# Output banks of FFNs and attentions that hold the tokens from their first step on

## The edit

- The output banks of the gated FFNs and of both attentions are opened by a product with the identity (open_bank), and then filled with the tokens (seed): for an attention with x, for a gated FFN with 2x plus its bias, since the FFN is halved. The output products add onto this, and the first no longer starts the bank afresh. In the FFNs VectorE seeds after the first slice's product of gate and up; in the first attention VectorE seeds after its last maxima; in the second attention ScalarE seeds at head 1.
- At the end the residual is gone. Statistics are taken from the bank; those of all tiles but the last are aggregated before the last tile's. ScalarE copies the tokens from the bank to x (fetch_tokens), scaled by SHARE (0.5 after a gated FFN), and variance and mean are scaled alike. GpSimd no longer adds the bias in the gated FFNs.
- The warming products after these stages no longer wait for the new x.
- In the first attention the output products of steps 33 and 34 stand at 36 and 37, and the banks are opened at 33 and 34. Two of the four early weight pieces are split later. ScalarE fetches the queries ahead of the exponentials of the same step. The sync engine sends high maxima, then sums and outputs (send_out), then low maxima, then inverses; before it sent high and low maxima, inverses, then sums and outputs.

```diff
+    def open_bank(self, s, t):
+        every = self.identb[:].unsqueeze(1).broadcast_to([P, 512 // P, P])
+        return self.nc.tensor.matmul(self.ps[:, s.y_bank(t), :].rearrange("p (i n) -> p i n", n=P), self.identb[:],
+                                     every, start=True, stop=False)
+    def seed(self, copy, s, t):
+        return copy(self.ps[:, s.y_bank(t), :], s.x_out[:, t, :]).then_inc(s.x_new, 1)
+    def finish_within(self, dve, s, done):
+        following, last = s.next, s.tiles_out - 1
+        for t in range(s.tiles_out):
+            if t == last:
+                self.aggregate(dve, following, range(last))
+            done(t)
+            self.statistics(following, t, self.ps[:, s.y_bank(t), :])
+        self.aggregate(dve, following, range(last, last + 1))
+        self.inverse_deviation(dve, following, range(s.tiles_out))
+        self.normalise(dve, following, range(s.tiles_out))
+    def fetch_tokens(self, act, s, tiles):
+        for t in tiles:
+            act.wait_ge(s.next.norm.stat, t + 1 if t < s.tiles_out - 1 else 2 * s.tiles_out)
+            self.nc.scalar.mul(s.x_out[:, t, :], self.ps[:, s.y_bank(t), :], s.SHARE).then_inc(s.x_new, 1)
...
     def norm_warm(self, pe, s):
-        pe.wait_ge(s.prev.x_new, s.prev.x_new_total)
+        if not s.prev.WITHIN:
+            pe.wait_ge(s.prev.x_new, s.prev.x_new_total)
...
 class GatedFfn:
         for j in tiles:
+            if i == 0:
+                pe.wait_ge(self.x_new, j + 1)
             tok = slice(P * j, P * j + P)
             for a, h, w in ((0, pr.f_hh, pr.f_hi), (1, pr.f_hh, pr.f_lo), (2, pr.f_hl, pr.f_hi)):
                 last = self.nc.tensor.matmul(pr.ps[:, 4 + j, :], h[:, par, tok], w[buf][:, down],
-                                             start=(i == 0 and a == 0), stop=(i == IT - 1 and a == 2))
+                                             start=False, stop=(i == IT - 1 and a == 2))
...
+    def seed(self, dve, t):
+        pr = self.pr
+        dve.wait_ge(self.y, t + 1)
+        self.nc.vector.scalar_tensor_tensor(out=pr.ps[:, self.y_bank(t), :], in0=pr.x[:, t, :], scalar=1.0 / self.SHARE,
+                                            in1=self.hb[:], op0=ALU.mult, op1=ALU.add).then_inc(self.x_new, 1)
...
-        def residual(j):
-            dve.wait_ge(self.y, j + 1)
-            xm = pr.x[:, j, :]
-            return self.nc.vector.scalar_tensor_tensor(out=xm, in0=pr.ps[:, 4 + j, :], scalar=0.5, in1=xm,
-                                                       op0=ALU.mult, op1=ALU.add).then_inc(self.x_new, 1)
-        pr.finish(dve, self, residual)
+        pr.finish_within(dve, self, lambda t: dve.wait_ge(self.y, self.tiles_out + t + 1))
...
 class SmallHeads:
-    AHEAD_RESULTS = {33: ((0, 0), (0, 1)), 34: ((0, 2), (0, 3))}
+    OPEN_STEPS = {33: (0, 1, 2), 34: (3,)}
+    AHEAD_RESULTS = {36: ((0, 0), (0, 1)), 37: ((0, 2), (0, 3))}
...
+            if n in self.TAKE_STEPS:
+                self.fetch(act, self.TAKE_STEPS[n])
             if m >= 0:
                 self.exponentials(act, m)
-            if n in self.TAKE_STEPS:
-                self.fetch(act, self.TAKE_STEPS[n])
...
             if n % self.GROUP == 0:
-                if self.GROUP < n <= H0:
-                    self.spread_maxima(sp, n // self.GROUP - 1)
+                turned = self.GROUP < n <= H0
+                if turned:
+                    self.spread_maxima(sp, n // self.GROUP - 1, (0,))
+                if n >= 3 * self.GROUP:
+                    self.send_out(sp, n // self.GROUP - 3)
+                if turned:
+                    self.spread_maxima(sp, n // self.GROUP - 1, (1,))
                 if 3 * self.GROUP < n <= H0:
                     self.spread_inverses(sp, n // self.GROUP - 4)
-                if n >= 3 * self.GROUP:
-                    self.send_out(sp, n // self.GROUP - 3)
...
 class RopeHeads:
+            if h == 1:
+                act.wait_ge(pr.tables_in, 48 + 16 * NT)
+                for t in range(QT):
+                    act.wait_ge(self.y, t + 1)
+                    pr.seed(nc.scalar.copy, self, t)
```

More of the change, by code:

```diff
@@ L312, in halves, with statistics @@
         return range(0, tiles // 2), range(tiles // 2, tiles)
-    def statistics(self, s, m):
-        s.norm.summed(self.nc.vector.bn_stats(self.n_st[:, m, :], s.x[:, m, :]))
+    def statistics(self, s, m, source=None):
+        s.norm.summed(self.nc.vector.bn_stats(self.n_st[:, m, :], s.x[:, m, :] if source is None else source))
     def aggregate(self, dve, s, tiles):
@@ L348, in narrow, with share @@
         at = 512 - NT * (4 - i)
-        return self.ps[:, s.NORM_BANK + 2, at + tiles[0]:at + tiles[-1] + 1]
+        return self.ps[:, s.SMALL_BANK, at + tiles[0]:at + tiles[-1] + 1]
+    @staticmethod
+    def share(s):
+        return s.prev.SHARE if s.prev is not None else 1.0
     def load_table(self, act, function):
@@ L360, in deviations @@
         act.wait_ge(s.norm.stat, 2 * (tiles[-1] + 1))
+        share = self.share(s)
         self.nc.scalar.activation(self.n_y[:, cols], self.n_mv[:, cols, 1], ACT.Sqrt,
-                                  bias=self.eps[:]).then_inc(self.deviation, 1)
+                                  bias=self.eps[:], scale=share ** 2).then_inc(self.deviation, 1)
+        if share != 1.0:
+            self.nc.scalar.mul(self.n_b[:, cols], self.n_mv[:, cols, 0], share).then_inc(self.deviation, 1)
     def normalise(self, dve, s, tiles):
+        mean = self.n_mv[:, :, 0]
@@ L365, in normalise @@
+        if self.share(s) != 1.0:
+            mean = self.n_b
+            self.deviated += 1
+            dve.wait_ge(self.deviation, self.deviated)
         dve.wait_ge(s.norm.root, s.norm.roots)
         for m in tiles:
-            self.nc.vector.tensor_scalar(self.n_xn[:, m, :], s.x[:, m, :], self.n_mv[:, m, 0:1],
+            if s.prev is not None and s.prev.WITHIN:
+                dve.wait_ge(s.prev.x_new, s.prev.x_new_total - s.tiles + m + 1)
+            self.nc.vector.tensor_scalar(self.n_xn[:, m, :], s.x[:, m, :], mean[:, m:m + 1],
@@ L492, in halve_biases @@
         act.wait_ge(self.tables_in, 48)
-        for hb in (self.hb0, self.hb1):
-            nc.scalar.mul(hb[:], hb[:], 0.5).then_inc(self.halved, 1)
+        nc.scalar.mul(self.hb1[:], self.hb1[:], 0.5).then_inc(self.halved, 1)
         nc.scalar.copy(self.maskb[:], self.maskf[:]).then_inc(self.halved, 1)
@@ L512 @@
     tiles = tiles_out = NT
-    x_new_total = TB
-    NORM_BANK = 4
+    x_new_total = 2 * TB
+    NORM_BANK, SMALL_BANK = 0, 3
     SPACED = APART = False
+    WITHIN, SHARE = True, 0.5
     GATE_UP, DOWN = slice(0, 2 * C * P), slice(2 * C * P, FFN_M)
@@ L521, in __init__ @@
         self.first_buf = first_buf
+        if tag == "ffn0a":
+            self.NORM_BANK, self.SMALL_BANK = 4, 6
         self.pr, self.nc, self.x, self.x_out, self.hb = pr, pr.nc, pr.x, pr.x, hb
@@ L545, in buf_of, with y_bank @@
         return (i + self.first_buf) % WBUF
+    @staticmethod
+    def y_bank(t):
+        return 4 + t
     def load(self, sp, i):
@@ L608, in gate_up_first @@
             if at:
+                if between:
+                    self.open(pe, tiles)
                 pr.norm_tensor(pe, self, between)
@@ L657, in down_rows, with open @@
             last.then_inc(self.down, 1)
+    def open(self, pe, tiles):
+        if self.prev is None:
+            pe.wait_ge(self.norm.lo, tiles[-1] + 1)
+        for t in tiles:
+            self.pr.open_bank(self, t).then_inc(self.y, 1)
     def tensor(self, pe):
@@ L662, in tensor @@
             self.pr.keep_warm(pe, self.NORM_BANK, self.pr.WARM_FIRST)
+            self.pr.norm_tensor(pe, self, first)
         else:
-            self.pr.norm_warm(pe, self)
-        self.pr.norm_tensor(pe, self, first)
+            self.pr.keep_warm(pe, self.y_bank(0), self.pr.WARM_NORM)
+            self.open(pe, range(TB - 1))
         if self.prev is None:
@@ L669, in tensor @@
             self.gate_up_first(pe, 0, second)
+            self.open(pe, second)
         else:
+            pe.wait_ge(self.prev.x_new, self.prev.x_new_total)
+            self.open(pe, range(TB - 1, TB))
+            self.pr.norm_tensor(pe, self, first)
             self.pr.norm_tensor(pe, self, second)
@@ L713, in scalar @@
         first, second = pr.halves(NT)
-        pr.load_table(act, ACT.Sqrt)
         if self.prev is None:
+            pr.load_table(act, ACT.Sqrt)
             pr.deviations(act, self, first)
@@ L724, in scalar @@
             pr.deviations(act, self, range(NT))
+            pr.fetch_tokens(act, self.prev, range(NT - 1, NT))
             pr.norm_scalar(act, self, range(NT))
@@ L744, in scalar @@
                 pr.halve_biases(act)
+        pr.load_table(act, ACT.Sqrt)
         if self.prev is None:
             self.next.ahead_scalar(act)
+        else:
+            pr.fetch_tokens(act, self, range(TB - 1))
+    def seed(self, dve, t):
[3 more added lines that the diff above has]
```

(71 more changed lines are left out.)

8 lines of the change are left out of this document (2 added, 6 removed).

## The computation

```
x = x + 0.5 * L0_ffn(layernorm(x))     # gated FFN, 512 -> 1376 -> 512, silu, biases
x = x + L0_attn(layernorm(x))          # 32 heads of 16, 8 key/value heads, causal, no bias
x = x + 0.5 * L0_ffn(layernorm(x))     # same weights
x = x + 0.5 * L1_ffn(layernorm(x))     # one linear layer 512 -> 512, 6-bit weights, bias
x = x + L1_attn(layernorm(x))          # 32 heads of 128, 8 key/value heads, rope, causal
x = x + 0.5 * L1_ffn(layernorm(x))

def layernorm(x): return (x - mean(x)) / sqrt(var(x) + 1e-5)
def L0_ffn(h):    return (silu(h @ w_gate.T + b_gate) * (h @ w_up.T + b_up)) @ w_down.T + b_down
```

## Baseline

| | |
|---|---|
| median of 3 runs | 626.34 us (614.57 to 627.0) |
| profiled execution, its own time | 615.48 us |
| its span, slowest core | 613.7 us (605.4 to 613.7) |
| mean granted clock of the cores | 0.983 to 1.000 |
| PE busy | 575.9 us, 94% |
| DVE busy | 337.4 us, 55% |
| ACT busy | 315.2 us, 51% |
| POOL busy | 328.0 us, 53% |
| chain that ended last | PE 78%, DVE 11%, ACT 4%, DMA 3% |

### One profiled run, no edit

How to read it: one execution, slowest core, us unless ns; L and a number is a source line. 1 busy time by engine, 2 the same in 40 slices (tenths; PEclk the granted TensorE clock), 3 DMA queues, 4 the chain that set the end, 5 groups by cost and what they waited for, 6 DMA issues and landing times.

```text
span 613.7 us, 9613 instructions; the slowest of 8 cores (605.4 to 613.7 us)
## 1 busy us (share of the span) xinstructions
PE 575.9 (94%) x3493; PEld 479.7 (78%) x3493; DVE 337.4 (55%) x849; ACT 315.2 (51%) x668; POOL 328.0 (53%) x254
## 2 busy tenths in 40 slices
PE   6999999898998998899999899899999999999976
PEld 6888887776766665788888679789998999989665
DVE  6155102657667823442223675677776777676644
ACT  3543333223565672543333455776676677756750
POOL 3688764300114261397664291786696768656411
PEclk9899999999898999999999998999999999999999
DMA  8632300083434321732210451242333234221000
GB/s 237 208 115 89 88 16 2 5 150 97 84 85 83 69 34 52 241 104 103 65 39 1 144 177 58 69 138 70 87 105 106 83 104 121 83 91 51 2 2 34
DMA packets 29183, 53.54 MB, mean 87 GB/s; under 512 B 9040, under 2 KB 9936, under 8 KB 29008
## 3 DMA queue, kind: packets, MB, share of 16 engines
q1 hardware_dynamic: 28896, 52.53, 30.5%
q10 hardware_dynamic: 240, 0.39, 0.4%
HBM read 44.65 MB, written 0.52 MB: 74 GB/s over the span
## 4 chain that ended last, share of the span: by engine, by line
PE 78%; DVE 11%; ACT 4%; DMA 3%; SPq 1%; issue 1%; ACTq 0%; DVEq 0%
PE ps L637 19%; PE ps L652 10%; PE ps L1812 6%; PE ps L1905 6%; PE ps L1880 5%; PE ps L1843 5%; PE ps L1826 4%; DVE ps L1291 3%; PE ps L1799 3%; PE ps L937 3%; PE ps L1157 2%; PE ps L1855 2%; PE ps L1188 2%; PE ps L1131 2%; PE ps L1066 2%; PE ps L1098 2%
## 5 line engine op out<-in xcount | busy, mean ns | idle before, releaser
L761 DVE SCALAR_TENSOR_TENSOR f_h<-ps,f_bias,f_silu 128x512 f32<-128x512 f32 (+1 forms) x24 | 16.8, 706 | 118.8 <-ACT f_silu L734 118.8
L788 POOL TENSOR_TENSOR f_lo<-f_raw,f_hi 128x1024 fp32r<-128x1024 f32 (+1 forms) x23 | 54.1, 2353 | 34.5 <-ACT f_hi L699 26.0
L637 PE MATMUL ps<-xh,f_hi 128*128 128x512 f32 (+1 forms) x176 | 67.8, 385 | 0.7 <-DVE xl L427 0.7
L637 PE MATMUL ps<-xl,f_hi 128*128 128x512 f32 (+1 forms) x176 | 67.7, 385 | 0.0
L637 PE MATMUL ps<-xh,f_lo 128*128 128x512 f32 (+1 forms) x176 | 67.7, 384 | 0.0
L1291 DVE CUSTOM_DVE_ANT_0 ps<-ps,a_causal 128x512 f32<-128x512 f32 (+3 forms) x128 | 58.8, 522 | 14.8 <-PE ps L1131 14.7
L1778 POOL TENSOR_TENSOR r_al<-r_raw,r_ah 128x512 fp32r<-128x512 f32 x40 | 51.0, 1293 | 14.3 <-DVE r_ql L2155 13.5
L1391 ACT ACTIVATE a_p<-ps 128x512 f32<-128x512 f32 (+1 forms) x96 | 43.6, 528 | 26.8 <-PE ps L1165 26.8
L815 POOL TENSOR_TENSOR f_hl<-f_h,f_hh 128x512 fp32r<-128x512 f32 (+1 forms) x24 | 30.1, 1259 | 50.7 <-ACT f_hh L739 50.7
L734 ACT ACTIVATE f_silu<-ps,f_bias 128x512 f32<-128x512 f32 (+1 forms) x24 | 15.5, 652 | 77.7 <-PE ps L637 74.8
L2148 POOL TENSOR_TENSOR r_t<-r_t,r_sw 128x512 f32<-128x512 f32 x22 | 28.3, 1284 | 48.7 <-DVE r_sw L1986 48.7
(11 more groups left out here) (202 smaller groups left out, 1735.5 us busy)
## 6 DMA issues: line engine op xcount, KB each, us to landing
r_raw<-in_at_w SPq DMA_DIRECT2D x80, 256.0 KB, 2.8
f_raw<-in_ffn_w SPq DMA_DIRECT2D x18, 769.0 KB, 4.5
a_raw<-in_at_w SPq DMA_DIRECT2D x10, 256.0 KB, 6.3
a_q<-a_qh SPq DMA_DIRECT2D x14, 128.0 KB, 4.4
x<-in_x SPq DMA_DIRECT2D x4, 256.0 KB, 5.1
a_k<-a_kh SPq DMA_DIRECT2D x16, 64.0 KB, 2.4
r_rope<-in_rope SPq DMA_DIRECT2D x1, 1024.0 KB, 7.4
a_q<-a_ql SPq DMA_DIRECT2D x7, 128.0 KB, 4.7
```

The source lines that it names most:

```text
L637: last = self.nc.tensor.matmul(pr.ps[:, bank, tok], w[buf][:, cols], x[:, c, tok], start=(c == 0 and a == 0), stop=(c == C - 1 and a == 2))
L788: self.nc.gpsimd.tensor_tensor(lo[:, part], raw[:, part], hi[:, part].bitcast(F32), ALU.subtract).then_inc(self.gu_lo, 1)
```

## On the chip

Run time went down by 1.2%.

The kernel after took 607.09 us in the median, against 620.46 us of the kernel before in the same comparisons (612.88 to 627.0 us). The ratio is 0.9882, with a 95% interval of 0.9856 to 0.9907: 1.2% faster, some 7 us.

The account below looks back on a forecast made before the run. TensorE, busy for 94% of the span, was taken to bound the kernel. Handovers 5.8 plus transfers 2.0 minus added work 1.5 gave 6.3 us off the profiled 615.5 us: 609 us, range 602 to 619 us.

Parts of the forecast that it names:

- Handovers: At the ends of both gated FFNs and both attentions, the chain after the last product shortens: 5.8 us off together.
- Transfers: In the first attention, sums leave one transfer earlier, each of five VectorE waits shrinks some 1 us: 2 us off.
- Costs: In gated FFNs and attentions, 14 opening products of 0.24 us, partly in idle time, with seeding: some 1.5 us added.
- The rival: First attention: later low maxima hold shifted scores, about 1.5 us in each of seven groups; seeds hold TensorE too: 620 us.

## Looking back

### Why the prediction was right in its sum and wrong in two of its three terms

The forecast was 609 us, 1% faster, with a range of 602 to 619 us. 607.09 us was measured, ratio 0.9882 (0.9856 to 0.9907). The sum of 6.3 us stands beside 5.2 us on the median core and about 7 us by the ratio, which goes by the slowest core. Its terms were 5.8 us less by shorter handovers between the stages, 2.0 us less by earlier transfers, and 1.5 us more for opening and seeding the banks; measured were 5.2 less, 3.9 less and 4.1 more. That the sum came out is luck: two misses of about 2 us and of opposite sign cancelled.

**The main cause** of the measured gain is the two reorderings inside the first attention, not the banks that hold the tokens. One is the transfer order: the sync engine sends the row sums and outputs ahead of the low maxima and the inverses. The other is the fetch order: ScalarE fetches the queries ahead of the exponentials. With both changed alone, and the residuals left as they were, the kernel kept a ratio of 0.991 to the one before. With the banks alone, and the old orders, it was 0.996. The median core, averaged over the executions, took 609.3 us before, 604.9 us with the orders alone, 607.5 us with the banks alone (two executions), and 603.6 us with both. The first attention, from its first projection to its last output product, fell from 124.8 to 120.9 us by the orders alone and rose to 126.1 us by the banks alone; with both it is 122.3 us.

**Handovers: right.** The forecast was that the residual (the addition of the bank to the tokens) leaves the chain after the last output product, and that all but one statistic and one aggregation move under the products: 1.4 us at each of two FFNs, 2.2 us at the first attention, 0.7 us at the second. These add up to 5.7 us; the forecast wrote 5.8. Measured, from the last output product of a stage to the first product of the next: 7.1 to 5.9 and 6.6 to 5.4 us behind the two FFNs, 8.2 to 6.1 and 6.1 to 5.4 us behind the two attentions, with the banks alone, 5.2 us together. The terms of the FFNs were a little too large because they took shares of instructions in a row. Four aggregations in a row took 0.29 us and a single one 0.19 us, so moving three saved 0.10 us; two statistics in a row took 1.19 us and a single one 0.71 us, so moving one saved 0.48 us.

**Transfers: the effect on the waits was put too small, and a second order was left out.** The forecast said that the sums leave one transfer of 0.6 us earlier and without the wait for the low maxima, that each wait of VectorE shrinks by 1 us, and that 2 us reach the end. In the trace of core 2 before, ScalarE's copy of a group's output ends at 175.31 us (174.72 and 0.59) and the transfer of its sums is issued 3.0 us later; between them stand the low maxima, with the wait for VectorE to make them, and the inverses. Timeline before, SPq being the sync engine's queue:

```profile
174.72 0.59 ACT L1408 COPY a_o<-ps 128x512 f32<-128x512 f32 x1
...
174.77 2.85 SPq L1578 DMA_DIRECT2D a_q<-a_mm  x2
...
177.66 0.61 SPq L1602 DMA_DIRECT2D a_r<-n_xn  x1
...
178.32 0.59 SPq L1585 DMA_DIRECT2D a_rs<-a_o  x1
...
178.95 0.70 SPq L1587 DMA_DIRECT2D a_oc<-a_o  x1
...
184.29 0.55 DVE L1321 RECIPROCAL a_rs<-a_rs 128x64 f32<-128x64 f32 x1 [3.44 <-DMA a_oc<-a_o]
```

and the same group after:

```profile
171.42 0.58 ACT L1487 COPY a_o<-ps 128x512 f32<-128x512 f32 x1
...
172.06 0.60 SPq L1673 DMA_DIRECT2D a_rs<-a_o  x1
...
173.41 0.28 DVE L1383 SCALAR_TENSOR_TENSOR a_mm<-ps,a_mm 16x128 fp32r<-16x128 f32 x1
...
173.77 0.57 SPq L1666 DMA_DIRECT2D a_q<-a_mm  x1
...
174.39 0.59 SPq L1690 DMA_DIRECT2D a_r<-n_xn  x1
...
177.35 0.55 DVE L1403 RECIPROCAL a_rs<-a_rs 128x64 f32<-128x64 f32 x1
```

The transfer goes at once, and VectorE does not wait for it any more. Four of VectorE's five waits for the sums are gone, and together the waits fell by about 8 us a core (11.5 to 3.7 us on core 2), where the forecast had 1 us for each, 5 us in all. Part of that came back as waits for TensorE's scores: with the orders alone these were 16.1 us on core 0, where they had been 13.3. With the transfer order put back in the kernel after, the first attention took 124.3 instead of 122.3 us, so by these traces this order is worth 1.9 us, near the 2 us of the forecast. The earlier fetch of the queries had no term in the sum; that is the step that failed here. With the banks and without this fetch the first attention took 126.1 us, with it 124.3 us: another 1.8 us. By the median core over several executions the split is 1.2 us for the transfer order and 2.7 us for the fetch, so only their sum, near 4 us, is firm. The cores' range in the first attention also narrowed with the fetch, from 3.4 to 1.4 us, which fits with the slowest core gaining more than the median one.

**Costs: forecast at 1.5 us, measured at 4.1** (2.0 us in the first FFN, 1.4 us in the first attention, 0.7 us in the second attention). The forecast took 14 opening products at 0.24 us, let those in the second FFN and the first attention largely fill idle time, and kept 1.5 us on the path with seeding. For the openings themselves this held: on core 0, three in the first attention took 0.81 us in a stretch where TensorE would have waited anyway. What failed is that nothing was added for what hangs on them: what a seed waits for, how long it takes beside GpSimd, and which products it pushes out of a gap.

In the first FFN 2.0 us were lost (5.9 to 6.9 us ahead of the first product of the down projection, 81.1 to 82.1 us behind it). VectorE may not seed until the bias is there, and the code waits for three tables. On core 0 the last one, which the seeds do not even use, landed at 27.70 us, and TensorE stood 2.07 us. The chain there, in which the last line is the down products:

```profile
9.11 18.59 DMA hb<-in_deq_b
...
27.72 0.71 DVE ps L823
...
28.57 3.05 PE ps L706 x12
```

On core 1 the tables were there at 23.21 us, but four seeds took 5.76 us instead of 2.5 us, beside GpSimd's subtractions. With the bias left out of the seed, so that it reads one input in SBUF, four seeds took 2.47 us, the stretch behind the first down product was 81.1 us again, and both stretches together fell from 89.0 to 87.3 us, beside 87.0 us before. With the bias loaded first it was 81.1 us too, although four seeds still took 5.8 to 6.0 us, since they then started earlier; there TensorE waited for weights on four cores, and the end of the first FFN, 2.1 us later than before, came back by only 0.9 us. In the second FFN, where the tables have long landed, two of the four seeds took 1.80 and 2.89 us on every core, and the stage took 92.5 us where it had taken 92.4. So long seeds cost nothing by themselves. A late table alone did, on core 0; on most cores the loss came of seeds that start late and are long.

In the first attention the banks cost 1.3 us under the old orders and 1.5 us under the new ones. Before, a pair of tiles' output products (six products) stood at each of the steps 33 and 34, and that of step 33 filled the wait for the last maxima; with both orders alone and the residuals as before, TensorE on core 0 ran like this:

```profile
214.18 0.23 PE L1165 MATMUL ps<-maskf,identb 128*128 128x128 bf16 x1
...
214.22 0.48 PE L1098 MATMUL ps<-a_wh,a_oth 128*128 128x512 f32 x1
...
215.46 0.40 PE L1098 MATMUL ps<-a_wh,a_otl 128*128 128x512 f32 x1
...
215.93 0.74 PE L1157 MATMUL ps<-a_q,a_k 128*128 128x512 f32 x3
```

In the kernel after the same gap holds three opening products, and TensorE waits:

```profile
213.73 0.81 PE L388 MATMUL ps<-identb 128*128 128x512 bf16 x3
...
215.40 0.74 PE L1237 MATMUL ps<-a_q,a_k 128*128 128x512 f32 x3 [0.86 <-DMA a_q<-a_mm]
```

Twelve output products, some 2.9 us, left these two steps. Yet from the mask product ahead of the gap to the next product with the values it took 5.1 us with them (214.18 to 219.25 us) and 4.6 us without (213.66 to 218.25 us), and the products still have to run, later. No run moved them alone, so that they are the loss is argued from the two traces and not shown. The linear FFN and second attention took 0.7 us more after than before. On the quickest core this stretch was 246.7 us before and with the orders alone, and 247.4 us in every kernel with the new banks, so 0.7 us goes with the banks; in every kernel some cores took 1.2 to 2.5 us more than the quickest, which moves the medians. Two openings and two seeds on ScalarE were added there, and they were not tried apart.

**The rival came in one group of seven.** The strongest way to a slower kernel was that low maxima, now two issues later, hold the shifted scores in each of seven groups, 1.5 us a group. In most groups VectorE has the low maxima only some 2 us after the high ones, and the two issues of sums and outputs fit into that time: in the group of core 2 above they are ready at 173.69 us and issued at 173.77. In the six groups ahead of the last, the low ones left 0.1 to 1.1 us after VectorE had them, on all cores; TensorE's waits for them there came to 0.3 us on one core and to none on the others. In the last group the low ones are ready 0.3 us after the high ones and leave late. Core 0 after:

```profile
211.40 0.28 DVE L1383 SCALAR_TENSOR_TENSOR a_mm<-ps,a_mm 16x128 fp32r<-16x128 f32 x1 [2.09 <-ACT a_mm L1478]
...
213.36 0.57 SPq L1666 DMA_DIRECT2D a_q<-a_mm  x1
```

That is 1.7 us after VectorE, on every core, where it was 0.4 us before. TensorE waits there for 0.86 us, the wait shown above for core 0; with the orders alone, where six output products fill the gap, it waited 0.3 us for the same transfer.

### What to carry to other kernels

When one queue issues transfers for several consumers, look at what a ready result waits behind, and price each place in the order by the wait of the entry ahead of it, not by its issue time alone: here 3 us in the group shown, not 0.6. When a residual is moved from a stage's end to its start, add to the sum the price of the start: what the seed must wait for, which engine's work it meets there, and which filling work it pushes out of a gap. Here 5.2 us at the ends cost 4.1 us at the starts. Check every forecast term against its own stretch: a sum that comes out can hide two misses.

### What the runs showed of the hardware

A VectorE instruction with two inputs in SBUF (128x512 f32, output in PSUM) took 0.69 us with GpSimd idle, and up to 2.89 us, 5.76 us for four, while GpSimd ran its 2.39 us tensor operations; with one input four took 2.47 or 2.48 us on all eight cores, on core 1 beside the same work. GpSimd lost time too: its 1.3 us subtraction took 1.74 us beside the seeds. This agrees with the Trainium skill, page "SBUF — State Buffer", section "Terms", by which VectorE and GpSimd share a pair of ports that is locked for a whole instruction and the loser is blocked fully; the longest seed is 2.20 us over the 0.69 us, within one GpSimd operation of 2.39 us.

The same program ended up to 8.3 us apart on the eight cores before, and the first attention alone ranged over 4.5 us (123.0 to 127.5 us), where VectorE waits five times for short transfers between partitions. With the two orders changed that stretch was 120.7 to 121.6 us. In the executions profiled the slowest core gained 9.2 us from the whole change and the median one 5.2 us. That slack in front of the short transfers is what narrows the cores is our reading; no run tried it alone.
